# Weighing, normalising and adding the expert rows at the end of a transformer and mixture-of-experts kernel: the work is dealt out anew between GpSimd, ScalarE and VectorE

### What does this kernel compute?

```python
gathered = jnp.take_along_axis(eo, selected[..., None], axis=2)
combined = jnp.sum(routing_weights[..., None] * gathered, axis=2)      # two expert rows per token
ffn = _ln_stats(combined) * out_ln_w + out_ln_b                        # (x - mean) / sqrt(var + eps)
...
xn = _layernorm(x, axis=-1)
out = x + attn_block(xn) + ffn(xn)
```

### What was edited?

GpSimd weighs all four pieces (two halves, two rows of each token) in wide products: three in place 4 and the last in place 6 of the last sequence. ScalarE weighs nothing; at the end it normalises `comb` tile by tile with a scale and a bias, and GpSimd computes the bias `nmr3` beside the reciprocal root. VectorE keeps the sums and the statistics; the product with `ow` becomes one broadcast product for each half (`shape`), and the final adds become `out(0, 2)` for the first half and one add for each of the last two sequences. GpSimd's two wide operations on `comb` go, and the stores follow the new order. The statistics of the two halves have buffers of their own in `ln3`.

```diff
 # SyncE
             sp.wait_ge(out_ready, 1)
-            put(slice(T // 2, T // 2 + TB))
-            sp.wait_ge(out0_ready, 1)
             put(slice(0, T // 2))
-            sp.wait_ge(out_ready, 2)
-            put(slice(T // 2 + TB, T))
+            for b in range(NB // 2, NB):
+                sp.wait_ge(out_ready, b)
+                put(slice(b * TB, (b + 1) * TB))
             sp.wait_ge(stored, 16 * (NB - 1))
...
 # GpSimd
+            def weigh(h, k):
+                own = slice(h * T // 2, (h + 1) * T // 2)
+                row = rowsk[:, k, own, :]
+                pool.tensor_tensor(row, row, gw[:, k, own].unsqueeze(2).to_broadcast([P, T // 2, D]), ALU.mult
+                                   ).then_inc(pool_weigh, 1)
+
             def end(n):
                 if n == 4:
-                    for b in range(NB // 2, NB):
+                    for b in range(NB):
                         pool.wait_ge(gathered[b], 16 * K)
                     pool.wait_ge(gates, 3)
-                    for k in range(K):
-                        row = rowsk[:, k, T // 2:T, :]
-                        pool.tensor_tensor(row, row, gw[:, k, T // 2:T].unsqueeze(2).to_broadcast([P, T // 2, D]),
-                                           ALU.mult).then_inc(pool_weigh, 1)
+                    weigh(0, 0)
+                    weigh(0, 1)
+                    weigh(1, 0)
+                if n == 6:
+                    weigh(1, 1)
...
-            norm3(0)
-            first = comb[:, 0:T // 2, :]
-            pool.wait_ge(rstd3_ready, 1)
-            pool.wait_ge(scaled3, 1)
-            pool.tensor_tensor(first, first, rstd3[:, 0:T // 2].unsqueeze(2).to_broadcast([P, T // 2, D]), ALU.mult
-                               ).then_inc(pool_w3, 1)
-            norm3(1)
-            pool.wait_ge(pool_w3, 1)
-            pool.wait_ge(dve_acc, 2)
-            pool.tensor_tensor(first, first, acc[:, 0:T // 2, :], ALU.add).then_inc(out0_ready, 1)
+            for h in range(2):
+                own = slice(h * T // 2, (h + 1) * T // 2)
                 pool.wait_ge(var3_ready, h + 1)
+                pool.tensor_tensor(rstd3[:, own], ln3[:, h, 3, :], power[:, :], ALU.pow).then_inc(rstd3_ready, 1)
+                pool.wait_ge(rstd3_ready, h + 1)
+                pool.tensor_tensor(nmr3[:, own], ln3[:, h, 0, :], rstd3[:, own], ALU.mult).then_inc(nmr3_ready, 1)
...
 # ScalarE
-                if n == 6:
-                    act.wait_ge(gates, 3)
-                    for b in range(NB // 2):
-                        act.wait_ge(gathered[b], 16 * K)
-                        for t in range(b * TB, (b + 1) * TB):
-                            act.activation(comb[:, t, :], rowsk[:, 0, t, :], ACT.Identity, scale=gw[:, 0, t:t + 1])
-                            ins = act.activation(rowsk[:, 1, t, :], rowsk[:, 1, t, :], ACT.Identity,
-                                                 scale=gw[:, 1, t:t + 1])
-                        ins.then_inc(act_weigh, 1)
+                if n >= 10:
+                    h = n - 10
+                    act.wait_ge(nmr3_ready, h + 1)
+                    for t in range(h * T // 2, (h + 1) * T // 2):
+                        ins = act.activation(comb[:, t, :], comb[:, t, :], ACT.Identity, scale=rstd3[:, t:t + 1],
+                                             bias=nmr3[:, t:t + 1])
+                    ins.then_inc(act_norm3, 1)
...
 # VectorE
-                v.wait_ge(*((act_weigh, 2), (pool_weigh, 2))[h])
+                v.wait_ge(pool_weigh, 2 * h + 2)
...
-                if h:
-                    v.wait_ge(rstd3_ready, 1)
-                ts(ln3[:, 3, :], ln3[:, 2, :], 1.0 / D, EPS, ALU.mult, ALU.add).then_inc(var3_ready, 1)
-                for t in tiles:
-                    ins = stt(comb[:, t, :], comb[:, t, :], ln3[:, 0, t % HT2:t % HT2 + 1], ow[:, :],
-                              ALU.subtract, ALU.mult)
-                ins.then_inc(scaled3, 1)
-                v.wait_ge(scaled3, h + 1)
-            def out(b):
-                v.wait_ge(rstd3_ready, 2)
-                v.wait_ge(dve_acc, b + 1)
-                for t in range(b * TB, b * TB + TB):
-                    ins = stt(comb[:, t, :], comb[:, t, :], rstd3[:, t:t + 1], acc[:, t, :], ALU.mult, ALU.add)
-                ins.then_inc(out_ready, 1)
+                ts(mine[:, 3, :], mine[:, 2, :], 1.0 / D, EPS, ALU.mult, ALU.add).then_inc(var3_ready, 1)
+            def shape(h):
+                v.wait_ge(act_norm3, h + 1)
+                own = comb[:, h * HT2:(h + 1) * HT2, :]
+                tt(own, own, ow[:, :].unsqueeze(1).to_broadcast([P, HT2, D]), ALU.mult).then_inc(shaped3, 1)
+                v.wait_ge(shaped3, h + 1)
+            def out(first, last):
+                v.wait_ge(dve_acc, last)
+                own = slice(first * TB, last * TB)
+                tt(comb[:, own, :], comb[:, own, :], acc[:, own, :], ALU.add).then_inc(out_ready, 1)
             def end(n):
                 if n == 8:
                     combine(0)
-                if n == 10:
+                if n == 9:
                     combine(1)
-                    out(2)
             sequences(attend, step, start=start, end=end)
+            shape(0)
+            out(0, 2)
+            shape(1)
+            out(2, 3)
             sum_up(NB - 1)
-            out(3)
+            out(3, 4)
```

More of the change, by code:

```diff
@@ L232, in program @@
         comb = sb("comb", [P, T, D])
-        st3 = sb("st3", [P, T // 2, 6])
-        ln3 = sb("ln3", [P, 4, T // 2])
+        st3 = st
+        ln3 = sb("ln3", [P, 2, 4, T // 2])
+        nmr3 = sb("nmr3", [P, T])
         rstd3 = sb("rstd3", [P, T])
@@ L275, in program @@
         norm1 = sem("norm1")
-        act_weigh = sem("act_weigh")
         act_warm = sem("act_warm")
-        scaled3 = sem("scaled3")
+        nmr3_ready = sem("nmr3_ready")
+        act_norm3 = sem("act_norm3")
+        shaped3 = sem("shaped3")
         pool_weigh = sem("pool_weigh")
-        pool_w3 = sem("pool_w3")
         gates = sem("gates")
@@ L301, in program @@
         var3_ready, rstd3_ready, out_ready = sem("var3_ready"), sem("rstd3_ready"), sem("out_ready")
-        out0_ready = sem("out0_ready")
         block = ctx.enter_context(nc.Block())
@@ L526, in start @@
                     pool.wait_ge(oid_ready, 1)
+            def weigh(h, k):
[3 more added lines that the diff above has]
+                                   ).then_inc(pool_weigh, 1)
             def end(n):
                 if n == 4:
-                    for b in range(NB // 2, NB):
+                    for b in range(NB):
                         pool.wait_ge(gathered[b], 16 * K)
                     pool.wait_ge(gates, 3)
-                    for k in range(K):
-                        row = rowsk[:, k, T // 2:T, :]
-                        pool.tensor_tensor(row, row, gw[:, k, T // 2:T].unsqueeze(2).to_broadcast([P, T // 2, D]),
-                                           ALU.mult).then_inc(pool_weigh, 1)
+                    weigh(0, 0)
[3 more added lines that the diff above has]
+                    weigh(1, 1)
             sequences(attend, step, start=start, end=end)
-            def norm3(h):
+            for h in range(2):
+                own = slice(h * T // 2, (h + 1) * T // 2)
                 pool.wait_ge(var3_ready, h + 1)
-                pool.tensor_tensor(rstd3[:, h * T // 2:(h + 1) * T // 2], ln3[:, 3, :], power[:, :], ALU.pow
-                                   ).then_inc(rstd3_ready, 1)
-            norm3(0)
-            first = comb[:, 0:T // 2, :]
-            pool.wait_ge(rstd3_ready, 1)
-            pool.wait_ge(scaled3, 1)
-            pool.tensor_tensor(first, first, rstd3[:, 0:T // 2].unsqueeze(2).to_broadcast([P, T // 2, D]), ALU.mult
-                               ).then_inc(pool_w3, 1)
-            norm3(1)
-            pool.wait_ge(pool_w3, 1)
-            pool.wait_ge(dve_acc, 2)
-            pool.tensor_tensor(first, first, acc[:, 0:T // 2, :], ALU.add).then_inc(out0_ready, 1)
+                pool.tensor_tensor(rstd3[:, own], ln3[:, h, 3, :], power[:, :], ALU.pow).then_inc(rstd3_ready, 1)
+                pool.wait_ge(rstd3_ready, h + 1)
+                pool.tensor_tensor(nmr3[:, own], ln3[:, h, 0, :], rstd3[:, own], ALU.mult).then_inc(nmr3_ready, 1)
         @block.scalar
@@ L1212, in link3 @@
                     v.wait_ge(comb_chain, n[0])
-                v.wait_ge(*((act_weigh, 2), (pool_weigh, 2))[h])
+                v.wait_ge(pool_weigh, 2 * h + 2)
                 own = slice(h * HT2, (h + 1) * HT2)
-                link3(tt(comb[:, own, :], (comb[:, own, :], rowsk[:, 0, own, :])[h], rowsk[:, 1, own, :], ALU.add))
+                mine = ln3[:, h, :, :]
+                link3(tt(comb[:, own, :], rowsk[:, 0, own, :], rowsk[:, 1, own, :], ALU.add))
                 for t in tiles:
@@ L1219, in combine @@
                 link3(ins)
-                moments(st3, ln3, comb_chain)
+                moments(st3[:, 0:HT2, :], mine, comb_chain)
                 n[0] += 3
```

(22 more changed lines are left out.)

### What does the profiler show before the change?

One profiled execution on the slowest core, in us unless ns is written; L12 is line 12 of the kernel. 1 busy time (PEld: TensorE's weight loads), 2 busy tenths in 40 slices (PEclk: granted clock), 3 DMA queues, 4 the chain that ended last, 5 costly groups with the idle time before them and its releaser, 6 DMA issues.

```text
span 279.0 us, 6019 instructions
## 1 busy us (share of the span) xinstructions
PE 202.9 (73%) x2151; PEld 151.5 (54%) x2151; DVE 188.9 (68%) x519; ACT 140.8 (50%) x349; POOL 157.7 (57%) x145
## 2 busy tenths in 40 slices
PE   0047602796799998677999988789999969687700
PEld 0033301353799877337699784376988834345600
DVE  3995899987265158896622379976224499776994
ACT  1057560127657789224647793256478932448200
POOL 1530053876468778876656777866451438940550
PEclk9998955597599999997999999979999999799975
DMA  7637002930149997400656976006575009100005
GB/s 209 190 105 196 0 0 90 332 149 5 29 142 276 374 304 209 148 2 12 186 168 180 299 216 195 4 12 197 131 203 183 28 21 271 33 2 1 0 0 150
DMA packets 23023, 36.65 MB, mean 131 GB/s; under 512 B 2833, under 2 KB 16402, under 8 KB 22994
## 3 DMA queue, kind: packets, MB, share of 16 engines
q1 hardware_dynamic: 20498, 31.15, 36.1%
q0 software_dynamic: 2496, 5.12, 6.5%
HBM read 30.56 MB, written 5.70 MB: 130 GB/s over the span
## 4 chain that ended last, share of the span: by engine, by line
PE 40%; DVE 34%; POOL 8%; issue 8%; ACT 4%; DMA 4%; SPq 1%; DVEq 0%; POOLq 0%; ACTq 0%
PE S L905 10%; PE EO L916 10%; DVE smax L1119 4%; DVE sc L1124 4%; DVE S L1117 3%; DVE pS L1130 3%; POOL expert_rows L505 3%; PE OV L888 3%; DVE pT L1044 2%; POOL xg L498 2%; DMA pk<-in_pk 2%; PE GA L881 2%; POOL pT L466 2%; PE S L815 2%; PE GB L881 2%
## 5 line engine op out<-in xcount | busy, mean ns | idle before, releaser
L505 POOL DMA_INDIRECT expert_rows<-eo,oid x39 | 43.8, 1123 | 34.5 <-DVE eo L1195 28.4
L498 POOL DMA_INDIRECT xg<-token_rows,gid x39 | 41.3, 1060 | 22.0 <-PE XT L897 10.0
L669 ACT ACTIVATE heT<-S,pk 128x128 f32<-128x128 f32 x156 | 44.7, 376 | 10.7 <-PE S L905 10.2
L466 POOL TENSOR_TENSOR pT<-pS,const 128x512 f32<-128x512 f32 x32 | 40.6, 1276 | 11.0 <-DVE pS L1130 10.9
L1195 DVE TENSOR_TENSOR eo<-EO,pk 128x128 f32<-128x128 f32 x39 | 11.3, 290 | 50.9 <-PE EO L916 46.3
L815 PE MATMUL S<-kx,qT 128*32 128x256 f32 x512 | 36.1, 412 | 11.9 <-DVE sc L1124 6.6
L905 PE MATMUL S<-xeT,pk 128*128 128x128 f32 x312 | 44.6, 289 | 0.0
L916 PE MATMUL EO<-pk,heT 128*128 128x128 f32 x312 | 42.9, 282 | 0.7 <-DVE eo L1195 0.7
L905 PEld LDWEIGHTS S<-xeT,pk 128*128 128x128 f32 x312 | 41.1, 205 | 1.6 <-issue 1.4
L636 ACT ACTIVATE pr<-sc 128x256 f32<-128x256 f32 x32 | 13.4, 418 | 55.1 <-DVE sc L1124 55.1
L916 PEld LDWEIGHTS EO<-pk,heT 128*128 128x128 f32 x312 | 39.5, 198 | 1.1 <-ACT heT L669 0.6
(11 more groups left out here) (188 smaller groups left out, 354.3 us busy)
## 6 DMA issues: line engine op xcount, KB each, us to landing
pk<-in_pk SPq DMA_DIRECT2D x39, 579.0 KB, 5.1
token_rows<-xhat SPq DMA_DIRECT2D x8, 256.0 KB, 3.6
pk<-expert_rows SPq DMA_DIRECT2D x8, 256.0 KB, 4.9
x<-in_x SPq DMA_DIRECT2D x4, 256.0 KB, 3.8
xg<-token_rows,gid POOLq DMA_INDIRECT x39, 4.8
expert_rows<-eo,oid POOLq DMA_INDIRECT x39, 4.6
m<-in_m SPq DMA_DIRECT2D x2, 256.0 KB, 3.6
out<-comb SPq DMA_DIRECT2D x2, 256.0 KB, 2.8
```

The costliest lines, as they stand in the source:

```text
L466: pool.tensor_tensor(pT[:, k, :, :, :].rearrange("p a g s q -> p (a g) s q"), pS[:, k, :, :].rearrange("p a g q -> p (a g) q").unsqueeze(2 ...
L498: pool.indirect_dma_start(xg[:, u, :], None, xh_d, bass.IndirectOffsetOnAxis(ap=gid[:, t:t + 1], axis=0)).then_inc(row_in[u], 16)
L505: pool.indirect_dma_start(es_d, bass.IndirectOffsetOnAxis(ap=oid[:, t:t + 1], axis=0), eo[:, u, :], None).then_inc(row_out[u], 16)
L669: ins = act.activation(heT[:, u, c * P:(c + 1) * P], S[u][:, c * P:(c + 1) * P], ACT.Gelu, bias=pk[:, b1 + c:b1 + c + 1])
```

### How long did it take before?

| | before |
|---|---|
| median of three runs | 280.46 us |
| the profiled execution | 280.87 us, of which the profile spans 279.0 us |
| VectorE (DVE) busy | 188.9 us, 68% |
| TensorE (PE) busy | 202.9 us, 73% |
| GpSimd (POOL) busy | 157.7 us, 57% |
| ScalarE (ACT) busy | 140.8 us, 50% |
| from 255.47 us, VectorE's add of the first half, to the end of its last operation | 19.66 us |

### What happened to the run time?

New time over old: 0.9937, so faster.

| | before | changed |
|---|---|---|
| median of 20 runs | 280.35 us | 278.68 us |
| lowest and highest | 279.07 and 283.05 us | 277.0 and 280.17 us |
| ratio to before, 95% interval | | 0.9937 [0.9916, 0.9958] |
| the profiled execution, its span | 280.87 us, 279.0 us | 277.38 us, 275.6 us |

A forecast was written before the change was run, and what follows sets the result against it. VectorE's chain to the end was the bound: some 16.6 us against 19.7 us, saving 3.1 us, or 1.3 us with a later start; 2.0 us was taken, giving 278.5 us, between 276.6 and 280.3 us.

The forecast's parts named there:

- VectorE's chain sets the end, and GpSimd's wide operations make it stand still: Last 25 us: VectorE hardly rests from 255.5 to 275.1 us, 19.7 us, standing still twice beside GpSimd's wide tensor_tensor.
- The two standstills: VectorE beside GpSimd: an add of 1.23 us took 2.80 us; four final products took 3.10 us against 1.14 us.
- TensorE has finished in the last 25 us: Kernel's end: TensorE is done, so a chain through VectorE sets the end.
- The new chain would take 16.6 us: From the first combine's add: some 16.6 us against 19.7 us, saving 3.1 us if that add begins as now.
- The two combines with the small add: First term of the new end chain, counted from the first combine's add: 8.75 us.
- the last product and adds: End of the new chain: shaping product 1.23 us and about 2.0 us for the last adds.
- The last eight ScalarE steps: New end chain: eight ScalarE steps of 0.29 us, about 2.4 us with their start.
- GpSimd's short product: New end chain, after GpSimd's power of 1.67 us: a short product of about 0.4 us.
- its slower case: Both holds real, GpSimd's power and short product each waiting about 1.2 us behind VectorE's wide products: 281.5 us.
- The add may begin later, by 0 to 1.8 us: First combine's add: at about 255.4 us, as now, if one hold delays VectorE; about 257.2 us if both do.
- Both holds of VectorE by the new weighing: GpSimd's third product, until 248.9 us, meets VectorE's gate-and-mix product wanted at 247.2 us; its fourth comes when VectorE normalises.
- the two savings that the prediction worked out: Whole kernel: 3.1 us saved if the first combine's add begins as now, 1.3 us if both holds delay it.

### Why the predicted time was right and its sum was not

The prediction named 278.5 us between 276.6 and 280.3 us; 278.68 us were measured, a gain of 1.8 us where 2.0 us had been named. The main cause of the gain is not the one that it named. Of 1.58 us that the two profiles differ by from one common point on (VectorE's first product of the last sequence), 1.11 us are won behind VectorE's last operation, by the stores; the arithmetic wins 1.56 us at the end and loses 1.09 us ahead of it, 0.47 us in all. With the first half's store alone moved back to the end, the kernel took as long as before the change, ratio 0.9997 [0.9963, 1.0030]. That store can leave early because the new finish completes the first half at 267.50 us, on VectorE, where GpSimd's add had completed it only at 272.35 us.

The small 0.47 us is what the new weighing leaves of a better finish. With the old weighing put back and the new finish and stores kept, the kernel ran at 0.9882 [0.9835, 0.9929] of the time before: the arithmetic won 2.12 us and the stores 1.18 us.

- **VectorE's chain sets the end, and GpSimd's wide operations make it stand still: right.** The two standstills and the sixteen scaling operations are gone, and the time from the first combine's add to VectorE's end fell from 19.66 to 18.10 us.
- **TensorE has finished in the last 25 us: wrong, and some 0.56 us hang on it.** It ran the last MLP until 263.6 us before and 265.0 us after. In the changed kernel it stood idle for 2.25 us while GpSimd's fourth weighing held VectorE's four normalising operations; its granted clock was then 0.50, the level of 1.2 GHz, for two microseconds, and ScalarE, which takes part in this MLP, began its first eight scaling steps 0.64 us after their bias was ready. With the old weighing, TensorE's clock was 1.00 there, the steps began after 0.03 us, and VectorE ended 17.54 us after the add. An execution of the changed kernel's arithmetic in which TensorE had no such wait took 17.52 us. That the wait is what lowers the clock is read from three traces with the wait and three without it, and no run tried it by itself.
- **The new chain would take 16.6 us: wrong by 1.5 us, in two terms.** (The terms as named add up to 16.45 us.) The two combines with the small add took 8.79 us (8.75 us named), the power with its start 1.72 us (1.67 us), and the last product and adds 3.28 us (3.2 us).
  - The last eight ScalarE steps took 3.22 us from the first's start to the next engine's, where 2.4 us were named. The prediction took 0.29 us for a step from the old weighing, which has a scale from a column and no bias. The new step has both from columns, and took 0.39 us.
  - GpSimd's short product, which gives the bias, and what follows it to ScalarE's start took 1.09 us, where 0.4 us were named. It waited for VectorE's wide product of 1.23 us, which had begun 0.31 us ahead of it, late for the reason just given. The prediction had such a wait only in its slower case. With VectorE made to wait for the short product, that one took 0.20 us and not 0.98 us, and VectorE ended 0.79 us sooner, counted from the add.
- **The add may begin later, by 0 to 1.8 us: right, 1.09 us.** Both holds of VectorE by the new weighing came: 2.21 us for 0.69 us in the product of gate and mix, and 2.70 us for 1.11 us in the four normalising operations, 3.1 us together. Some 1.8 us of it fell into waits that VectorE had before, 0.94 us for TensorE and 0.90 us for ScalarE's weighings, and 0.2 us more into the overlap of operations that no longer wait. With the old weighing put back both holds vanished and the add came 1.09 us sooner; with the new weighing alone, on the old finish, it came 1.08 us later than before. (The middle of the two savings that the prediction worked out, 3.1 and 1.3 us, is 2.2 us and not the 2.0 us that it took.)
- **The last store was left as it was: the term that the sum lacked.** Before, the stores of 512 and 256 KB were both issued at about 273.3 us, and the last of 256 KB joined the same block at 275.2 us; the span ended 3.87 us after VectorE. In the new order the first half is complete 5 us ahead of VectorE's end and its store is out of the way, so 2.76 us remained. The issue times stood in the trace before: three stores from 273.3 to 275.2 us at some 285 GB/s make 3.7 us for 1 MB.

That the total came out so near was luck. Two errors of opposite sign, an arithmetic that was 1.5 us slower than named and stores that were 1.1 us faster, left the sum 0.4 us beside the trace and 0.2 us beside the measured time. A right total is no proof of its terms.

Two rows of the kernel before would have helped. The first would have sized the ScalarE steps: it is an older use of the same ScalarE form, four steps with scale and bias from columns in 1.65 us, 0.39 us each and 0.48 us for one alone; the second would have narrowed the later start: it is a wait of VectorE that such a start fills:

```profile
16.12 1.65 ACT L565 ACTIVATE xn<-x,lnt 128x128 f32<-128x128 f32 x4 [14.12 <-DVE lnt L980]
```

```profile
253.87 0.69 DVE L1188 TENSOR_TENSOR xhat<-OV,mix 128x512 f32<-128x512 f32 x1 [0.94 <-PE OV L888]
```

In the changed kernel's chain of waits (start us, us, what) the new steps read the same, 2.31 us for six:

```profile
267.22 2.31 ACT comb L688 x6
```

The Trainium skill, "ScalarE: Activation LUTs", section "What ACT_TABLE_LOAD costs", states that each operand taken from a column adds about 93 ns to a ScalarE operation and that operations in a row overlap by about as much. The trace agrees: 388 ns alone and 0.29 us in a row with one such operand, 480 ns and 0.39 us with two.

The Trainium skill, "SBUF — State Buffer", section "SBUF: two separate sides", states that VectorE and GpSimd share a pair of ports which whichever starts first holds for its whole instruction, against a VectorE operation with two SBUF inputs or in a mode that uses two ports. The trace agrees in both directions: VectorE's 0.69 us product took 2.21 us behind a weighing, and GpSimd's 0.20 us product took 0.98 us behind VectorE's product, while VectorE's product with one operand in PSUM kept its 0.69 us.

What stays open: the timed runs of the new weighing alone, 1.0006 [0.9974, 1.0039], do not by themselves show the 1.1 us that its trace shows as lost; the two holds were taken away together only, so that neither has a price of its own; and where VectorE was made to wait for the short product, the runs gained some 3.7 us on the kernel before, 1.2 us more than the traces account for.

### What carries over to other kernels?

Price the end of a kernel as three pieces: the chain to the last operation, the waits that a delay falls into, and the transfers that are still queued when the last store is issued; a store that is issued some microseconds sooner can be worth more than what rebuilt arithmetic nets. When work moves between GpSimd and VectorE, write down for each wide operation what the other engine runs at that time, in both directions, short operations on the critical chain too, and which third engine waits for the one that is held. Take an operation's duration from a row of the same form, with the same kinds of scale and bias.

### What did the runs show of the hardware?

- A GpSimd product of eight columns that alone takes 0.20 us ended 0.06 us after VectorE's wide product of 1.23 us in three kernels, whenever it had begun: at 266.31 us against 266.25 us in the changed kernel, at 266.38 against 266.32 us with the old weighing, and at 267.84 against 267.78 us with the late store.
- VectorE's tensor_scalar with one fp32 tensor in SBUF is held by a GpSimd product as well: four of them took 2.70 us for 1.11 us.
- GpSimd's power over eight columns took 1.64 to 1.67 us, and 2.01 us where VectorE's add of two SBUF tensors had begun just ahead of it.
- The stores ran at about 285 to 300 GB/s, and a store of 256 KB landed 2.3 us after its issue with the queue empty, and up to 3.3 us after it in the block of three of the kernel before.
- In three kernels with the new weighing TensorE waited 2.24 to 2.25 us for VectorE's held operations; in the MLP behind it the granted clock stood at 0.50 (1.2 GHz) for two to three microseconds, and its second pair of 128x512 matmuls took 1.91 or 1.92 us. In the other three traces TensorE had no such wait, the clock was 1.00 (2.4 GHz) in that MLP, and the pair took 1.02 us.
